# Sixteen spare matmuls a group ahead of TensorE's wait for the rotated q and k, in a windowed-attention and expert kernel

### Which function is being tuned?

```
n = layernorm(x);  q, k, v = n @ W_qkv + b_qkv      # 8 heads of 8 channels, windows of 64 tokens
q, k = rotate(q), rotate(k)                          # two-axis rotary positions
a = softmax(q @ k^T / sqrt(8) + mask) @ v            # the mask only in the last third of the windows
x = x + roll(a) @ W_proj + b_proj
t = layernorm(x);  p = softmax(t @ router^T);  two of eight experts by top_k, gates normalised
x = x + sum over the two of gate * (silu(t @ w1_e^T) * (t @ w3_e^T)) @ w2_e^T      # hidden width 682
```

### What was edited?

In every step from group b = 8 on (LAG_PROJ is 8; in the loops b is no constant, so there always) that has a tile to turn, TensorE first waits for `s_qktc` of the tile before, and then, before its wait for `s_qkbd`, issues spare matmuls into the bank of the turned q and k: six where j is 0 or 3, two where j is 1 or 2. Each multiplies the bf16 identity by the bf16 mask read three times over (192 columns); what they write is overwritten by the turn that follows. The order of the two waits is exchanged, and a nop (`hold`) stands behind each.

```diff
                 t, par = s - LAG_TURN, (j - LAG_TURN) % 2
                 if ok(t):
+                    after(pe, s_qktc, t, 1)
+                    if not (isinstance(b, int) and b < LAG_PROJ):
+                        hold(pe)
+                        for _ in range(6 if j in (0, G - 1) else 2):
+
+                            pe.matmul(ps_turn[:, 0:3 * N], ident_b, mask_b.unsqueeze(1).to_broadcast([P, 3, N]), start=True, stop=True)
                     after(pe, s_qkbd, t, 0)
-                    after(pe, s_qktc, t, 1)
+                    hold(pe)
                     pe.transpose(ps_turn[:, 0:P], qk_bd[:, par, 0, :, :], ident)
                     pe.matmul(ps_turn[:, P:P + N], qk_bd[:, par, 1, :, :], pair, start=True, stop=True).then_inc(s_turn, 1)
```

### What does the profiler show before the change?

One profiled execution on the slowest core, in us unless ns is written; L12 is line 12 of the kernel. 1 busy time (PEld: TensorE's weight loads), 2 busy tenths in 40 slices (PEclk: granted clock), 3 DMA queues, 4 the chain that ended last, 5 costly groups with the idle time before them and its releaser, 6 DMA issues. The chain is left out here.

```text
span 795.2 us, 20947 instructions
## 1 busy us (share of the span) xinstructions
PE 688.0 (87%) x4891; PEld 449.3 (56%) x4891; DVE 596.1 (75%) x2019; ACT 393.4 (49%) x1024; POOL 514.5 (65%) x524
## 2 busy tenths in 40 slices
PE   2998898988898988898610999999999999999992
PEld 2776776766676666676410555555555555555551
DVE  4799969998999988899540577777777777777773
ACT  1455535555555555455311455555555555555551
POOL 3123666777677766665677377767677676767776
PEclk9999859898989989899655899999999999999997
DMA  9400000000000000000013244444344443444442
GB/s 340 169 8 9 22 21 13 17 19 20 20 20 20 22 19 17 20 18 24 23 27 72 39 45 46 45 46 45 44 46 45 46 45 44 45 46 45 45 45 15
DMA packets 83983, 34.17 MB, mean 43 GB/s; under 512 B 80427, under 2 KB 80876, under 8 KB 83436
## 3 DMA queue, kind: packets, MB, share of 16 engines
q0 software_dynamic: 27504, 10.10, 13.9%
q1 hardware_dynamic: 56444, 23.67, 11.6%
HBM read 20.19 MB, written 13.34 MB: 42 GB/s over the span
## 5 line engine op out<-in xcount | busy, mean ns | idle before, releaser
L1071 POOL DMA_INDIRECT out<-y_out,token x159 | 248.1, 1560 | 111.5 <-DVE y_out L955 77.1
L1011 POOL DMA_INDIRECT expert_rows<-rows,slot_u x144 | 147.8, 1026 | 55.2 <-issue 35.4
L502 PE MATMUL bank<-xs,w_sb 64*128 64x384 f32 x510 | 179.9, 497 | 1.4 <-ACT xs L630 0.8
L503 PE MATMUL bank<-xs,w_sb 64*128 64x384 f32 x510 | 180.2, 497 | 0.0
L973 DVE TENSOR_TENSOR hid<-gate_h,bank 128x384 f32<-128x384 f32 x255 | 141.0, 554 | 39.4 <-ACT gate_h L641 22.0
L641 ACT ACTIVATE gate_h<-bank 128x384 f32<-128x384 f32 x255 | 125.4, 492 | 53.7 <-PE bank L503 53.7
L502 PEld LDWEIGHTS bank<-xs,w_sb 64*128 64x128 f32 x510 | 92.1, 188 | 84.1 <-issue 34.8
L516 PE MATMUL bank<-hid,w_sb 128*64 128x384 f32 x612 | 110.0, 494 | 0.0
L503 PEld LDWEIGHTS bank<-xs,w_sb 64*128 64x128 f32 x510 | 92.1, 188 | 0.0
L399 PE MATMUL bank<-k_bd,qkt 128*128 128x512 f32 x144 | 91.3, 722 | 0.0
L650 ACT ACTIVATE y_odd<-bank 64x384 f32<-64x384 f32 x51 | 24.9, 487 | 101.0 <-PE bank L516 101.0
(11 more groups left out here) (129 smaller groups left out, 1330.9 us busy)
## 6 DMA issues: line engine op xcount, KB each, us to landing
xin<-expert_rows SPq DMA_DIRECT2D x51, 99.0 KB
xin<-expert_rows SPq DMA_DIRECT2D x51, 96.0 KB
w_sb<-w SPq DMA_DIRECT2D x1, 3072.0 KB, 22.3
out<-y_out,token POOLq DMA_INDIRECT x159, 3.1
out<-res_all SPq DMA_DIRECT2D x18, 128.0 KB
expert_rows<-rows,slot_u POOLq DMA_INDIRECT x144
x_all<-x_win SPq DMA_DIRECT2D x1, 1664.0 KB, 8.9
res_all<-x_res SPq DMA_DIRECT2D x1, 1664.0 KB, 12.4
```

The lines of the kernel that those rows point to most:

```text
L502: pe.matmul(ps_h[c % RING], w13_sb[0:C, e, c, :], xs[0:C, :], start=True, stop=True)
L503: pe.matmul(ps_g[c % RING], w13_sb[C:2 * C, e, c, :], xs[C:2 * C, :], start=True, stop=True).then_inc(s_h, 1)
L1011: pool.indirect_dma_start(rows_dram, bass.IndirectOffsetOnAxis(ap=slot_u[:, i // 2, i % 2:i % 2 + 1], axis=0), rows[:, i // 2, i % 2, :], ...
L1071: pool.indirect_dma_start(out, bass.IndirectOffsetOnAxis(ap=token[:, c:c + 1], axis=0), y_out[:, c, :], None, compute_op=ALU.add).then_inc ...
```

### What were the times without the change?

| | us |
|---|---|
| median of three runs (lowest, highest) | 797.75 (797.47, 798.89) |
| the profiled execution, its own time | 797.36 |
| its span in the profile | 795.2 |
| PE, DVE, ACT, POOL busy in the span | 688.0, 596.1, 393.4, 514.5 |
| PE weight loads busy | 449.3 |
| mean granted clock of TensorE | 0.905 |

### Faster or slower?

New time over old: 0.9869, so faster.

The changed kernel takes 787.0 us (median of four runs, 784.37 to 789.49) against 797.61 beside it: a ratio of 0.9869, 95% interval 0.983 to 0.9907, 10.6 us faster. The forecast was 791.0, range 785.5 to 799.5: right in direction and inside the range, with a gain some 4 us too small.

A forecast was written before the change was run, and what follows sets the result against it. The prediction took TensorE's cold clock (15.7 us) over DVE's pace to bound the attention. Gains of 8.8 us less 1.5 and 0.5 gave 6.8 net: 797.36 - 6.8 = 790.6, median 791.0, range 785.5 to 799.5.

The forecast's parts named there:

- The clock as cause, and DVE as the floor: Attention pipeline: TensorE's cold clock costs 15.7 us; when warm, DVE sets the pace at 19.7 us a group.
- The spares' price: Spare matmuls before L413: 0.083 us each warm, 0.161 cold; warm they lie in the wait and cost nothing.
- The place of the falls: Of 16 clock falls, 12 follow j = 0 or 3 waits; nine go, those at loop entries and behind two spares stay.
- 16 becomes about 8: Cold stretches of TensorE's clock left in the attention after the change, with about 40 us cold.
- counter-term for spares in cold stretches: Spares in remaining cold stretches take 4.6 us of TensorE, a third of it on the path: 1.5 us lost.
- where a loop's code is entered, DVE itself is late: At loop entries DVE's rotated rows come late (L810 1.44 us against 0.69), so TensorE waits 1.59 and 2.01 us.
- As long at the last entry: TensorE's wait at L413 at the last loop entry, taken to be as long as 2.01 us.
- half of one: Of the two 6.8 us cold stretches at the later loop entries, half of one goes: 1 us gained.
- The prices of the clock: Attention's cold stretches: 6 us for the long one, 2 for each of 6.8 us, 0.3 for each short one.
- The sum, 6.8 us: Net gain of the whole kernel: 8.8 us gained, less 1.5 for spares in the cold and 0.5 for catching up.
- the term for late adds: Attention's loss from late rotated rows, not from the clock: 0.8 + 1.2 + 1.2 = 3.2 us.
- slower: Rival: falls come as before and spares lengthen cold steps at L413, about 5 us on the path: 803; chance 0.18.

The follow-up runs named there:

- e1: Changed kernel without its spare matmuls, exchanged waits and nops kept: 796.72 us, ratio 0.9997 to the kernel before.
- e7: Changed kernel with spares of 16 columns in place of 192, same number and weight loads: 796.43 us, ratio 1.0005 to the kernel before.
- e4: Changed kernel with six spares at j = 1 too (6, 6, 2, 6): 783.35 us, ratio 0.9805 to the kernel before.
- e2: Changed kernel with spares only at j = 0 and 3 (6, 0, 0, 6): 786.86 us, ratio 0.9861 to the kernel before.
- e3: Changed kernel with spares only at j = 1 and 2 (0, 2, 2, 0): 797.15 us, ratio 1.0001 to the kernel before.
- e12: The changed kernel itself, measured again: 785.32 us, ratio 0.9894 to the kernel before.
- e9: Changed kernel with its sixteen spares a group moved to the start of TensorE's next step: 798.48 us, ratio 1.0036 to the kernel before.
- e11: Changed kernel with spares behind the `s_qkbd` wait and six at j = 1 too (6, 6, 2, 6): 803.52 us, ratio 1.0109 to the kernel before.
- e5: Changed kernel with the same spares behind the `s_qkbd` wait instead of before it: 780.78 us, ratio 0.9817 to the kernel before.
- e10: Changed kernel with the same sixteen spares a group placed before the scores: 789.07 us, ratio 0.9929 to the kernel before.

### Why was the prediction right, and where it was not?

- The clock as cause, and DVE as the floor: right. e1 and e7 take away the streaming, and the gain goes; the warm group with short adds stayed at 19.8 us in the mean (19.2 to 20.8) over all kernels.
- The spares' price: right (0.082 us for 0.083). Six in front of the wait fit at j = 0 and 3, none of the 16 costs a warm group anything, and e4's twenty are no slower. The wait left at j = 0 is 0.36 us, forecast 0.3. The exchanged waits and nops cost nothing (e1: 0.9997).
- The place of the falls: right in kind. Six ahead of each j = 0 and 3 wait carry the gain, two at j = 1 and 2 alone carry none (e2, e3). Of the four stretches left one stands behind the first loop entry (98.3 us) and two behind j = 1 steps (166.6 and 306.5), as forecast.
- The term that was mis-sized is the number of falls left: "16 becomes about 8", and it became 4 (2 in e12); cold 17.0 and 10.2 us against "about 40". With that the counter-term for spares in cold stretches, 1.5 us, was probably too high; no run shows it by itself.
- The step that was wrong is "where a loop's code is entered, DVE itself is late". There is no loop entry at 283.15 us: tile 54 is turned in the second pass of the masked loop. TensorE's waits of about 2 us were those at 284.72 and 328.16 (tiles 54 and 62). "As long at the last entry" was a wrong reading, since L413 shows no wait there (350.34). The late adds are collisions with POOL. I held those waits for fixed and kept "half of one" of the two later long stretches. Tiles 52 to 64 gave 5.3 us instead of about 1, since both long stretches went and two late adds became one.
- The prices of the clock were about right. A single long stretch without late adds costs 2.0 us (three groups of 21.85 us against 19.82, two of them with 2 us of a short stretch besides), forecast 2. With late adds such a group is 2.9 us longer, of which the collision alone is about 0.7. The three late pairs, taken at 3.2 us, are nearer 2 by that, and the short stretches cost 0.5 us a group, forecast 0.3.
- One slip in the working: between 271.64 and 338.19 us lies one short stretch (309.3), not two, and 7.5 - 2.4 - 0.3 leaves 4.8 us for the two long ones where the text has 3.9. With 2.4 each in place of 2 the sum changes by 0.2 us.
- The sum, 6.8 us, met 9.8 between the two profiles and 10.6 between the medians. Part of that nearness is luck: the number of falls left differed between the two profiles of the changed kernel (4 and 2), and the term for late adds had the wrong cause. Of the rivals "slower" came true only for other placements (e9, e11), by a mechanism that none of the prediction's had.

Open: what brings POOL's burst onto DVE's adds. Between the profiles of e5 and e11 four spares a group, 0.33 us of TensorE, stand against none and nine collisions at j = 0. They reach DVE as 0.31 us more of waiting for L373; how they reach POOL was not found. Moving POOL's three operations to another step was not tried. e9 and e10 mix both effects, so that they don't say how much the place in the step matters for the clock alone. Why e4 and e5 beat the changed kernel is open too: they have fewer cold stretches and late adds, but each shows it in one profile.

### What carries over to other kernels?

Where a clock falls behind waits of the busiest engine though no wait is long, streaming columns put near the waits can hold it up, and the test for it is to keep the instructions and take their columns away. Price the cold clock by units of work at either level, but check first whether the units differ in something else: here the longest cold stretches followed a collision of DVE with POOL, which costs some 0.7 us a group by itself. Where one operation has two durations, look at what the other engines ran beside it before giving it a cause. Small shifts decide whether such a collision comes and repeats (19.8 us a group in e5, 21.5 in e11), so each placement has to be timed; two edits that help apart (e4, e5) made the slowest kernel together.

### What was not expected of the hardware?

The same spares behind the wait did at least as well as in it (780.78 against 785.3 to 787.0 us; ratios 0.9817 against 0.9869 and 0.9894). Every long fall of the clock came behind a j = 0 step, 23 of 26 behind late adds. f32 transposes of 128 columns held TensorE's clock as bf16 matmuls did. And DVE's two-input adds of 64 x 128 f32, 0.69 us a pair, take 1.44 us when POOL's tensor operations run beside them, while the multiply with a PSUM operand stays at 0.42; a part of the kernel's floor, 0.75 us a group by the estimate above, is of this kind.
